# A vision-transformer tower: score tiles in a ring of three PSUM banks that the dense work shares, and one value accumulator

## What was changed

The scores go through a ring of three banks, which are the work banks 2, 3 and 4 of now five; the dense stages use all five, inside a core only 0 and 1 are work banks. The values have a single accumulator, and both halves of a quad are multiplied in one run of sixteen instructions at the end of the next quad. The order inside a quad goes from (S M S V M S M S V, where the first maxima tile stands ahead of the second score tile) to S M S M S S M V. The last quad's values come before, not after, the transposes of the second group of heads. One wait of DVE ahead of the embedding is gone, and the jobs have other banks.

```diff
-        ("emb_0", "e", 1), ("emb_1", "e", 2), ("xt2_0", "c1", 0), ("xt2_1", "c1", 1),
-        ("g2_0", "c1", 2), ("g2_1", "c1", 0), ("g2_2", "c1", 1), ("mean", "e", 0), ("var", "e", 1),
+        ("emb_0", "e", 3), ("emb_1", "e", 4), ("xt2_0", "c1", 2), ("xt2_1", "c1", 1),
+        ("g2_0", "c1", 0), ("g2_1", "c1", 1), ("g2_2", "c1", 0), ("mean", "e", 1), ("var", "e", 1),
         ("ot2_0", "c2", 0), ("ot2_1", "c2", 1), ("mt1", "a", 2), ("ot2_2", "c2", 0),
-        ("v1_0", "a", 1), ("v1_1", "a", 2), ("xt1_0", "e", 0), ("xt1_1", "e", 1),
-        ("at_0", "c2", 2), ("at_1", "c2", 0), ("g1_0", "e", 1), ("proj_0", "c2", 2), ("proj_1", "c2", 0),
-        ("g1_1", "e", 1), ("g1_2", "e", 2), ("v2_0", "c1", 0), ("v2_1", "c1", 1),
-        ("ft_0", "c2", 2), ("ft_1", "c2", 0), ("up", "c2", 1)]
+        ("v1_0", "a", 3), ("v1_1", "a", 4), ("xt1_0", "e", 2), ("xt1_1", "e", 1),
+        ("at_0", "c2", 3), ("at_1", "c2", 4), ("g1_0", "e", 0), ("proj_0", "c2", 2), ("proj_1", "c2", 3),
+        ("g1_1", "e", 1), ("g1_2", "e", 4), ("v2_0", "c1", 0), ("v2_1", "c1", 2),
+        ("ft_0", "c2", 3), ("ft_1", "c2", 4), ("up", "c2", 1)]
+ORDER = ["scores", "maxima", "scores", "maxima", "scores", "scores", "maxima", "values"]
...
-NBANK = 3
-LENT = NBANK - 1
+NBANK = 5
+RING = [2, 3, 4]
...
-        sc_bank = [bank("sc_bank0"), bank("sc_bank1")]
         work = [bank(f"work{k}") for k in range(NBANK)]
-        av_bank = [bank("av_bank"), work[LENT]]
+        sc_bank = [work[k] for k in RING]
+        av_bank = bank("av_bank")
...
-                if B.c1:
-                    dve.wait_ge(shift_done[0], i + 1)
                 if B.e:
                     if B.a:
                         dve.wait_ge(tok_kept, i + 2)
                     embedding(B, 0)
...
                 for q in range(QUADS):
-                    for j in range(4):
+                    j = n = 0
+                    for work_ in ORDER:
                         step = 4 * q + j
...
+                        if work_ == "scores":
+                            if scores is not None:
+                                scores_of(scores, step)
+                            between(step)
+                            j += 1
+                        elif work_ == "maxima":
+                            if maxima is not None:
+                                for_maxima(maxima, AHEAD + 3 * q + n)
+                            n += 1
+                        elif scores is not None and q > 0:
+                            times_values(scores, q - 1)
+
+            def scores_of(scores, step):
+
+                s, u, number, rings = scores
+                b, h0, T = step_of(step)
+                if step == 0:
+                    pe.wait_ge(mrows_in[s], 16 * (u + 1))
+                if step < len(RING) and above(rings[step]):
+                    pe.wait_ge(read[RING[step]], rings[step])
+                if above(STEPS * number + step + 1 - len(RING)):
+                    pe.wait_ge(exp_done, STEPS * number + step + 1 - len(RING))
+                for h in (0, 1):
+                    last = nc.tensor.matmul(
+                        sc_bank[step % len(RING)][0:ROWS[T], h * S:(h + 1) * S],
+                        part(stack_k[s], KM, h0 + h, b, COLS[T]),
+                        part(stack_q[s], KM, h0 + h, b, slice(0, S)), start=True, stop=True)
+                last.then_inc(sc_full, 1)
+
+            def times_values(scores, q):
+
+                s, u, number, rings = scores
                 four, b = divmod(q, IMGS)
...
+                pe.wait_ge(exp_done, STEPS * number + 4 * (q + 1))
+                if b == 0 and above(FOURS * number + four):
+                    pe.wait_ge(av_read, FOURS * number + four)
+                for T in range(2):
+                    for h in range(4):
+                        last = nc.tensor.matmul(
+                            av_bank[2 * DH * h:2 * DH * (h + 1), b * S:(b + 1) * S],
+                            val[s][:, 2 * b + T, 4 * four + h, :], probs[:, q % 2, T, h, :],
+                            start=T == 0, stop=T == 1)
+                last.then_inc(av_full, 1)
...
                 core(scores, maxima, beside)
                 if scores is not None:
+                    times_values(scores, QUADS - 1)
                     attention_rows(B, s, 1, scores[2])
-                    times_values(scores, QUADS - 1, 0)
-                    times_values(scores, QUADS - 1, 1)
                 if maxima is not None:
                     max_columns(B, 1 - s, maxima[2])
```

More of the change, by code:

```diff
@@ L91 @@
 assert STEPS == AHEAD + 3 * QUADS
-NBANK = 3
-LENT = NBANK - 1
+NBANK = 5
+RING = [2, 3, 4]
+assert STEPS % len(RING) == 0
 FIRST = 3
@@ L127, in last, with rings @@
         return k, self.before[k]
-    def lent(self, s):
+    def rings(self, s):
         stop = [other for other, _, _ in JOBS].index(f"ot{s + 1}_0")
-        return self.before[LENT] + sum(self.has(unit) for _, unit, k in JOBS[:stop] if k == LENT)
+        return [self.before[bank] + sum(self.has(unit) for _, unit, k in JOBS[:stop] if k == bank)
+                for bank in RING]
     def after(self, times=1):
@@ L497, in evacuate_values @@
                     nc.scalar.copy(attT[:, four, :, :].rearrange("p b s -> p (b s)"),
-                                   av_bank[four % 2][:, 0:W]).then_inc(av_read, 1)
+                                   av_bank[:, 0:W]).then_inc(av_read, 1)
                 for q in range(QUADS):
@@ L509, in exponentials @@
                             probs[0:ROWS[T], q % 2, T, 2 * hp:2 * hp + 2, :],
-                            sc_bank[step % 2][0:ROWS[T], 0:2 * S].rearrange("p (h s) -> p h s", h=2),
+                            sc_bank[step % len(RING)][0:ROWS[T], 0:2 * S].rearrange("p (h s) -> p h s", h=2),
                             ACT.Exp, scale=float(DH) ** -0.5).then_inc(exp_done, 1)
@@ L923, in times_values @@
-            def times_values(scores, q, T):
-                s, u, number, lent = scores
-                four, b = divmod(q, IMGS)
[L928 to L939, removed]
+                        if work_ == "scores":
[9 more added lines that the diff above has]
+                            times_values(scores, q - 1)
@@ L1055, in ffn_output @@
                         rows_times(B, "down", [hid], [down_w[:]])
-                whole_core(B, 0, (0, i, B.cores, B.lent(0)) if B.c1 else None,
+                whole_core(B, 0, (0, i, B.cores, B.rings(0)) if B.c1 else None,
                            (1, i - 1, B.passes) if B.c2 else None, ffn_output)
@@ L1085, in work_2 @@
                         image_sum(B, "var", lambda T: e_img[0:ROWS[T], T, :])
-                whole_core(B, 1, (1, i - 1, B.cores + int(B.c1), B.lent(1)) if B.c2 else None,
+                whole_core(B, 1, (1, i - 1, B.cores + int(B.c1), B.rings(1)) if B.c2 else None,
                            maxima_2, work_2)
```

## What the kernel has to compute

```python
# first attention, per image; the second has the same form
q = jnp.einsum('bshd,hed->bshe', xh, Wq) + bq[None, None]
k = jnp.einsum('bshd,hed->bshe', xh, Wk) + bk[None, None]
v = jnp.einsum('bshd,hed->bshe', xh, Wv) + bv[None, None]
att = jax.nn.softmax(jnp.einsum('bshd,bthd->bhst', q, k) / jnp.sqrt(jnp.float32(D_HEAD)), axis=-1)
msa = jnp.einsum('bhst,bthd->bshd', att, v).reshape(n, SEQ, HIDDEN_D)
...
h = h + _L0_attn_ref(_layernorm(h, axis=-1), ...)
h = h + _L0_ffn_ref(_layernorm(h, axis=-1), ...)
```

## Where the time went without the edit

| what | before |
|---|---|
| time, median of 3 runs | 4433.78 us (4431.75 to 4433.88) |
| time of the profiled execution | 4435.49 us |
| its span | 4433.7 us |
| PE busy | 4136.1 us (93%) |
| DVE busy | 2843.0 us (64%) |
| ACT busy | 2590.6 us (58%) |
| POOL busy | 2115.8 us (48%) |
| PE in the chain that ended last | 76% of the span |
| PE waiting for DVE's maxima (L650), before maxima matmuls | 54.2 us, 144 times |
| one pass of the loop, 2023.60 to 2092.90 us | 69.30 us, of which PE busy 66.10 |

### Its profile

One profiled execution on the slowest core, in us unless ns is written; L12 is line 12 of the kernel. 1 busy time (PEld: TensorE's weight loads), 2 busy tenths in 40 slices (PEclk: granted clock), 3 DMA queues, 4 the chain that ended last, 5 costly groups with the idle time before them and its releaser, 6 DMA issues.

```text
span 4433.7 us, 118621 instructions
## 1 busy us (share of the span) xinstructions
PE 4136.1 (93%) x37256; PEld 2885.0 (65%) x37256; DVE 2843.0 (64%) x8798; ACT 2590.6 (58%) x6081; POOL 2115.8 (48%) x2759
## 2 busy tenths in 40 slices
PE   6999999999999999999999999999999999999986
PEld 4666666666666666666666666666666666666653
DVE  3666666666666666666666666666666666666662
ACT  1465565666566556566566556556656666656653
POOL 3444554544544544544544445445445445545532
PEclk7999999999999999999999999999999999999997
DMA  3345445445445545544544544544554454454431
GB/s 95 79 75 84 78 71 85 80 67 85 82 66 84 82 69 82 77 76 79 78 78 76 79 79 75 78 82 75 76 83 75 74 84 78 71 84 79 69 51 26
DMA packets 384896, 337.45 MB, mean 76 GB/s; under 512 B 51792, under 2 KB 376528, under 8 KB 376528
## 3 DMA queue, kind: packets, MB, share of 16 engines
q1 hardware_dynamic: 384848, 336.83, 46.2%
HBM read 81.23 MB, written 19.37 MB: 23 GB/s over the span
## 4 chain that ended last, share of the span: by engine, by line
PE 76%; ACT 8%; DVE 6%; issue 6%; POOL 3%; ACTq 0%; SPq 0%; DVEq 0%; DMA 0%; POOLq 0%
PE sc_bank L914 12%; PE mx_bank L892 12%; PE work L1021 11%; PE av_bank L935 10%; PE work L979 7%; PE work L990 6%; PE work L946 5%; PE work L935 5%; PE work L966 3%; PE work L1001 2%; DVE maxes L650 2%; PE work L1122 2%; ACT xn L550 2%; ACT probs L508 2%; ACT attT L497 1%
## 5 line engine op out<-in xcount | busy, mean ns | idle before, releaser
L650 DVE TENSOR_REDUCE maxes<-mx_bank 128x2 f32<-128x394 f32 (+1 forms) x3072 | 1644.9, 560 | 785.2 <-PE mx_bank L892 763.1
L508 ACT ACTIVATE probs<-sc_bank 128x394 f32<-128x394 f32 (+1 forms) x3072 | 1437.2, 499 | 477.5 <-PE sc_bank L914 470.0
L914 PE MATMUL sc_bank<-stack_q,stack_k 99*128 99x197 bf16 (+1 forms) x6144 | 1035.7, 251 | 62.8 <-ACT probs L508 58.8
L892 PE MATMUL mx_bank<-stack_k,stack_q 96*128 96x197 bf16 (+1 forms) x6144 | 1018.5, 252 | 64.3 <-DVE maxes L650 54.2
L380 POOL TENSOR_TENSOR parts<-rest,ones 128x394 bf16<-128x394 f32 x384 | 324.0, 844 | 1079.4 <-DVE rest L693 1079.4
L892 PEld LDWEIGHTS mx_bank<-stack_k,stack_q 96*128 96x128 bf16 (+1 forms) x6144 | 542.2, 106 | 422.8 <-issue 201.8
L914 PEld LDWEIGHTS sc_bank<-stack_q,stack_k 99*128 99x128 bf16 (+1 forms) x6144 | 532.4, 106 | 313.2 <-ACT probs L508 252.7
L1021 PE MATMUL work<-const,xin 128*128 128x192 f32 (+1 forms) x3072 | 544.9, 327 | 0.8 <-DVE down_b L640 0.7
L935 PE MATMUL av_bank<-probs,val 128*32 128x197 f32 x8192 | 528.2, 341 | 0.0
L1021 PEld LDWEIGHTS work<-const,xin 128*128 128x128 f32 (+1 forms) x3072 | 456.7, 166 | 28.4 <-issue 1.3
L693 DVE SCALAR_TENSOR_TENSOR rest<-work,const,parts 128x394 f32<-128x394 f32 x384 | 231.7, 616 | 333.6 <-ACT parts L524 333.6
(11 more groups left out here) (123 smaller groups left out, 6170.0 us busy)
## 6 DMA issues: line engine op xcount, KB each, us to landing
xin<-x_dram SPq DMA_DIRECT2D x64, 1182.0 KB, 5.2
stack_q<-parts SPq DMA_DIRECT2D x768, 98.5 KB, 3.6
stack_k<-parts SPq DMA_DIRECT2D x768, 98.5 KB, 4.9
stack_q<-parts SPq DMA_DIRECT2D x768, 49.2 KB, 4.4
stack_k<-parts SPq DMA_DIRECT2D x768, 49.2 KB, 2.4
out_dram<-res SPq DMA_DIRECT2D x64, 192.0 KB
out_dram<-res SPq DMA_DIRECT2D x64, 103.5 KB
const<-const_dram SPq DMA_DIRECT2D x1, 3683.0 KB, 11.8
```

Source lines behind the costliest of these rows:

```text
L508: nc.scalar.activation(probs[0:ROWS[T], q % 2, T, 2 * hp:2 * hp + 2, :], sc_bank[step % 2][0:ROWS[T], 0:2 * S].rearrange("p (h s) -> p h s ...
L650: nc.vector.tensor_reduce(maxes[0:ROWS[T], 2 * b + T, h:h + 2], mx_bank[step % 2][0:ROWS[T], 0:2 * S].rearrange("p (h s) -> p h s", h=2), ...
L892: last = nc.tensor.matmul(mx_bank[step % 2][0:ROWS[T], h * S:(h + 1) * S], part(stack_q[s], KS, h0 + h, b, COLS[T]), part(stack_k[s], KS, ...
L914: last = nc.tensor.matmul(sc_bank[step % 2][0:ROWS[T], h * S:(h + 1) * S], part(stack_k[s], KM, h0 + h, b, COLS[T]), part(stack_q[s], KM, ...
```

## On the chip

Slower: a run takes 1.5% more time than it did.

The time went up, from 4432.76 us (median of 4 runs, 4430.69 to 4433.88) to 4500.35 us (median of 4 runs, 4494.87 to 4501.69). The ratio is 1.0151, with a 95% interval of 1.0133 to 1.0168: slower by 1.5%, a small change but clear of the interval, where 3.6% faster was forecast. The profiled execution of the kernel after is the fastest of its four (4494.87 us); the other three lie between 4499.73 and 4501.69 us.

What follows compares the result with a forecast made beforehand. PE, busy for 93% of the span, was taken to bound the kernel where the change acts. The terms summed as 4434 - 255 + 75 + 19 = 4273 us, between 4215 and 4340, with a 0.93 chance of faster.

Steps and rivals of the forecast that it cites:

- The list of what is added: New costs in the core: bank waits 75 us, last quad's values 19 us; the single accumulator should be read in time.
- the accumulator: In the core's values: the single accumulator should be read in time; no cost was put on it.
- strongest way to the other side: DVE and ACT late in each quad, dense jobs stopped by unread banks: 2.2 us per core, 4460 us; slower 0.03.
- The gain from merging the value runs: In each core, five quads merge their runs of eight, saving 0.23 us each: 1.15 us per core, 147 us.
- The new bank waits of 0.13 us per quad: At a quad's third maxima tile, fourth score tile similarly tight: 0.8 us per core, about 100 us, increase put at 75.
- The waits that were to go: Most of 51.0 us for the last copy of the values and of 58.8 us of scores waiting for exponentials goes.
- The last quad's values, a loss of 19 us: At each core's end, values closely follow their exponentials, with an ACT copy between: 0.15 us per core, 19 us.
- The dense stages, 10 us: In the dense stages, the extra work banks may give 10 us more.
- The sum of these: Whole kernel: about 255 us removed, 75 and 19 us added, giving 4273 us.
- the ledger of the core: In the cores: gains of 147 us and most of 51.0 and 58.8 us, less losses of 75 and 19 us.

## Looking back

### Why the prediction was wrong

It said 4273 us, 3.6% faster, and 4500.35 us was measured, 1.5% slower.

**The main cause is a new wait of 1.36 us of PE, once in every pass of the loop, and the TensorE clock that falls to half behind it.** The variance of the images is formed on PE from a tiny DVE result, `e_img`, after the score tile of step 7 of the second core. DVE makes it only after reducing the fifth of the core's maxima tiles, since it works its own list in order. The change lengthened this path on both sides:

- On PE, the old order had a score tile, a maxima tile, another score tile and eight value instructions between that maxima tile and the variance job, 1.26 us from start to start. In the new order only two score tiles lie between, 0.53 us from start to start if nothing waited.
- On DVE, `e_img` was ready 1.02 us after the start of that maxima tile (2060.32 to 2061.34) and is now ready 2.02 us after it (2014.01 to 2016.03). The tile now comes 0.65 us after the one before it (2013.36) instead of 1.44 us (2058.88), so DVE is still at earlier work and begins its reduction 1.07 us after the tile's start instead of 0.38; `e_img` itself takes 0.31 us longer.

PE therefore stood still for 1.36 us in each of 64 passes (87.5 us in all), and for the next 6.83 us the granted clock was 0.50, that is 1.2 GHz instead of 2.4. A pass of the changed kernel takes 68.27 us with the fall of the clock and took 65.34 us in the two passes that had the wait without it; with the variance job moved behind the next run of values (step 9 in place of 7), and nothing else changed, it takes 63.61 us and the kernel 4216.1 us, 284 us less. In the profiled executions the difference is 279 us (4493.1 against 4214.0), of which 272 fall in the last 60 passes: the wait makes about (65.34 - 63.61) x 60 = 104 us of them and the clock up to (68.27 - 65.34) x 60 = 176 us; these come to 280 and not 272, mainly because after two of the waits the clock did not fall and after a third it fell for half as long. A wait of 1.61 us put at nearly the same place of the old kernel, by one more addition on DVE and the job one step earlier, took that from 4432.9 to 4726.4 us, with the same 6.83 us at half clock: the fall doesn't need the new order.

The Trainium skill (TensorE: Matmul & The Clock Gate, Part 1) says that the array's clock has these two levels and is set by how busy the PE has been recently. This case's traces agree on the levels, 0.50 and 1.00, and on the kind of cause: without the wait the clock stays at 1.00 from one pass to the next.

Point by point:

- *The list of what is added.* This is the step that failed. It looked for new waits only in the banks and buffers that the diff names: the third maxima tile, the fourth score tile, the last values, the accumulator. The diff also moves what stands *between* the score tiles: a small job tied to "after step 7" keeps its number, but the value run that used to separate it from its producer went to the end of the quad. That a wait of PE costs more than its length was nowhere in the sum. The forecast's strongest way to the other side did say that bursts of maxima would run DVE late, which is the part of the wait that lies on DVE, but it saw no job of PE's that hung on it; it named another one, for a bank that is not free, and came to 4460 us with 2.2 us of new waits per core. The trace shows one wait of 1.36 us per pass, and a loss greater than its length.
- *The gain from merging the value runs, 0.23 us for each, 147 us in all.* Right. In the kernel with the variance job moved, splitting them again, with one maxima tile between the halves, cost 105.4 us, 0.165 us for each of 640 quads; the timelines show 0.18 us, as the split also hides 0.05 us of bank waits.
- *The new bank waits of 0.13 us per quad.* Right in size, and only partly at the place that was named: with the runs of sixteen the third maxima tile starts 0.48 us after the pair of score tiles began, where two back-to-back tiles would take 0.35, and about 0.08 of the 0.13 us already stand at the fourth score tile, since with a run of values in the maxima tile's place they are there too. They are too short to appear among the profile's listed waits.
- *The waits that were to go.* The 51.0 us before the transposes of the accumulator's copy fell to 0.8 us, as said. Scores waiting for exponentials fell from 58.8 to 32.7 us, and not by "most". Those 32.7 us are a wait of about 0.5 us in most passes, in the second quad of the first core.
- *The last quad's values, a loss of 19 us.* About right, in one core of the two. The values of the last two quads form one row of 32 instructions in the timeline, 1.55 us long in the first core of a pass and 1.88 in the second (at 360.80 and 392.57 us of the kernel after); in code the second half can only wait for its exponentials. That is 0.33 us per pass, 21 us in all. The list of waits has only 1.3 us of it, since by its count PE is idle for just 0.13 us each time. Against it stands a small gain that the forecast left out, as the last two quads are now also one run.
- *The dense stages, 10 us.* Too small. In the kernel with the job moved, from the first embedding matmul to the first of the second attention's groups PE takes 9.59 us instead of 9.90, and from the first attention's values to the second group of matmuls of the feed-forward's first product (`fTB`) 14.47 instead of 14.92: 0.76 us per pass, 49 us in all. The two cores give the rest of the 3.34 us per pass, 1.15 and 1.44 us, which is 166 us in all.
- *The sum of these.* 4273 us was forecast without the wait, and without the wait 4216 us was measured, 57 us less, mostly the dense stages. In the cores the forecast's terms, gains less losses, come to 151 us against 166 measured. So the ledger of the core was sound, and the result went the other way through one job that was not in it.

### What to carry to other kernels

When the order on a nearly full engine is changed, list every job that hangs on the old positions, the tiny ones above all, and compare for each the distance to its producer before and after, on both engines: how late the producer now runs, and how little work is left to cover it. A wait on PE has two prices: its length, and what the clock takes behind it (here 1.36 us idle, which made a pass 1.73 us longer, then 2.93 us lost). If a change makes the kernel slower while PE's instruction count stays and its busy time grows, look at the granted clock stretch by stretch first: the mean, 0.943 against 0.985, told more than the busy share, 93% in both.

### What the runs showed of the hardware that was not expected

**A wait of 1.36 us brings the clock down, not only a long one.** The old kernel has up to 0.49 us of idle time in front of a maxima tile in each pass, and the mended one 0.49 and 0.47 us; neither loses its clock in the steady passes. At 1.36, 1.61 and 2.92 us once a pass the clock fell in nearly every pass, for 3.41 or 6.83 us. Waits between 0.5 and 1.36 us did not occur in the steady passes of any kernel. In two passes of the changed kernel the wait of 1.36 us did not bring it down, so the length alone doesn't decide.

**A tiny DVE instruction ends only when GpSimd's large one beside it does.** `e_img`, an addition of 128 x 4 elements from two SBUF tiles, took 164 ns in the median before and 471 ns after, which makes 0.3 us of the 1.36 us. Timelines of DVE and GpSimd in the kernel after, both at the wait:

```profile
2014.00 0.56 DVE L653 TENSOR_REDUCE maxes<-mx_bank 69x2 f32<-69x394 f32 x1
2014.48 0.62 DVE L696 SCALAR_TENSOR_TENSOR rest<-work,const,parts 128x394 f32<-128x394 f32 x1
2015.01 0.15 DVE L740 TENSOR_TENSOR sq_img<-dev_img 128x4 f32<-128x4 f32 x1
2015.08 0.56 DVE L653 TENSOR_REDUCE maxes<-mx_bank 128x2 f32<-128x394 f32 x1
2015.56 0.47 DVE L743 TENSOR_TENSOR e_img<-sq_img,mv_img 128x4 f32<-128x4 f32 x1
```

```profile
2015.17 0.84 POOL L383 TENSOR_TENSOR parts<-rest,ones 128x394 bf16<-128x394 f32 x1 [1.07 <-DVE rest L696]
```

`e_img` ends at 2016.03, GpSimd's instruction at 2016.01. In the run with the wait of 1.61 us they end at 479.60 and 479.58 us, `e_img` having taken 0.84 us. In the kernel before they end together as well, at 2061.34 and 2061.33; `e_img` started there only 0.15 us before GpSimd's instruction ended, and so took 0.16 us. DVE's reduction of 394 columns out of PSUM, beside the same GpSimd instruction, keeps its 0.56 us. The Trainium skill (GPSIMD Engine Reference, Specifications) says that GpSimd shares its SBUF interfaces with VectorE and contends with DVE instructions that have two SBUF inputs. These times agree with that; no run here took the GpSimd instruction away, so it is argued and not shown.
